# A causal mask for the row maxima, added by the matrix engine instead of the vector engine

## The chip, the core and the metric

The kernel runs on one core of a Trainium2 chip. A core has TensorE (matrix products, whose results land in the PSUM memory), VectorE (DVE), ScalarE (ACT), GpSimd (POOL) and SyncE (SP, which here only issues DMAs). Each engine works through its own queue in order, and semaphores order the engines among each other. The metric is device time in microseconds (us) for one execution.

## The reference

The computation is a transformer block: a modulated layer norm, causal attention, a second modulated layer norm and a mixture of experts with two of 16 experts for each token. The change lies in the attention alone. With B=4 sequences of L=1024 tokens, D=512 and 16 heads of 32:

```python
att = jnp.einsum('bhqd,bhkd->bhqk', q, k) * scale
causal = jnp.tril(jnp.ones((L, L), dtype=bool))
att = jnp.where(causal, att, -jnp.inf)
p = jax.nn.softmax(att, axis=-1)
y = jnp.einsum('bhqk,bhkd->bhqd', p, v)
```

The softmax needs the maximum of each row of `att` over the keys that the mask leaves.

## The kernel before, in words

Heads are worked off in 16 groups (`i`) of four heads. A group takes 24 steps, and in each step every engine has a written list of jobs. For each group the scores are computed twice. `score_rows` (line 505) makes them with the queries on the partitions, in 48 pieces of one head, one tile of 128 queries (`qt`) and up to 512 keys (`kc`), and VectorE takes each row's maximum in `maximum` (lines 844 and 847). One step has two such pieces. Of the 48 pieces, 16 (`kc < qt // 4`) lie wholly to the left of the diagonal and are 512 wide; the other 32 end at the diagonal and are 128, 256, 384 or 512 wide, 8 of each in a group and so 128 of each in the program. The maxima are turned and written as extra rows of the query operand, so that the second product, `score_columns` (lines 533 and 538), with the keys on the partitions, comes out with the maximum already taken off. Its exponential on ScalarE (line 684) goes straight into the product with V (`values`, line 556). At each of its 512 diagonal blocks of 128x128 a second matmul (line 538) adds the mask: the stationary operand is `mask_r`, the moving one the identity `ident_r`, both 32 bit wide.

For the row maxima of the 32 diagonal pieces the mask is added by VectorE itself: one custom instruction adds `later_b` (0 and -1e30, bfloat16) to the scores in PSUM, writes them back and keeps the smallest of the negated values in an accumulator, and a second instruction (`DVE_READ_ACCUMULATOR2_ANT`) writes this accumulator to `neg_max`.

Beside this, in a third of the steps, the projection of the next group runs (line 483, 12 matmuls of 384 columns for each of 8 tiles), followed by the rotation of q and k on VectorE and POOL (lines 912, 917, 1144), its transposition on TensorE (line 492) and a split in high and low parts (lines 727, 898). All these results share 7 PSUM banks, `ring`. The bank of each use is fixed by a table, and TensorE waits in `bank_free` until the bank's former use has been read: for a row-maximum piece that is the semaphore `s_max`, which line 844, or the second instruction of line 847, raises.

A matmul with a new stationary operand is two instructions of TensorE: the weight load (`PEld` in the trace) and the product (`PE`). The load of the next one may run while the product before it streams.

Of the kernel before, what the change touches and what calls it, by code (L numbers as in the profile page):

```python
# [16 lines left out]
B, L, D, H = 4, 1024, 512, 16  # L17
# [133 lines left out]
def adaln_block(nc, x, w_qkv_t, w_o_t, wg_t, bal, w1, w2, c_t, w_mod, ident, mask, rope, k_ones,  # L151
# [13 lines left out]
    with ctx:  # L165
# [14 lines left out]
        ident_r = keep("ident_r", [P, P], f32r)  # L180
        ident_f = ident_r[:, :].bitcast(f32)
# [31 lines left out]
        with ExitStack() as part:  # L213
            def sb(name, shape, dt=f32):
# [14 lines left out]
            mask_r = sb("mask_r", [P, P], f32r)  # L229
            later_b = sb("later_b", [P, QC], bf16)  # L230
# [44 lines left out]
            mask_f = h2[:, 0:P]  # L275

            ident_in_sb = x_hat[:, 0:P]

            c_in, ident_in, const_in = sem("c_in"), sem("ident_in"), sem("const_in")
            raw_w_in = [sem(f"raw_w_in{g}") for g in range(3)]  # L280
# [5 lines left out]
            mask_ready, later_ready, ident_ready, fixed_rows = (  # L286
                sem("mask_ready"), sem("later_ready"), sem("ident_ready"), sem("fixed_rows"))
# [28 lines left out]
            early_dve, early_act, early_top = sem("early_dve"), sem("early_act"), sem("early_top")  # L316
            stack_dram = nc.dram_tensor("stack_dram", [GROUPS * G, P, 4, 2 * P], f32, kind="Internal").ap()

            with nc.Block() as block:
                @block.sync  # L320
                def _(sp):
# [67 lines left out]
                    sp.dma_start(ident_in_sb, ident).then_inc(ident_in, 16)  # L389
                    load_mod(CA)  # L390
                    for step in TIMELINE:
                        if step == FIRST_STEP + 1:
                            for dst, src in ((trig[:, :, :, :, :], rope), (mask_f, mask), (k_ones_sb[:, :], k_ones),
                                             (w_gate[:, :, :], wg_t)):
                                sp.dma_start(dst, src).then_inc(const_in, 16)
# [36 lines left out]
                def _(pe):  # L432
# [63 lines left out]
                    def score_rows(i, m):  # L496
# [22 lines left out]
                    def score_columns(step):  # L519
# [7 lines left out]
                        if step == 0:  # L527
                            pe.wait_ge(mask_ready, 1)
# [1157 lines left out]
```

## Time and profile before

| what | us |
|---|---|
| median of 3 runs | 1683.36 |
| the three runs | 1679.32 to 1684.93 |
| the profiled execution, device time | 1683.36 |
| its span, first to last instruction | 1681.6 |

| engine | busy us | share of the span |
|---|---|---|
| TensorE products | 1437.2 | 85% |
| TensorE weight loads | 1052.8 | 63% |
| VectorE | 1244.7 | 74% |
| ScalarE | 835.3 | 50% |
| GpSimd | 759.4 | 45% |

The profiled execution took the same time as the median, and its span lies 1.8 us below that. The share is an average over several stages: a prologue of some 100 us with modulation and first loads, attention up to about 1255 us, then routing, the experts from about 1300 to 1600 us, and the final sum. Products are pipelined and their ends are modelled in the trace, so durations of products overlap; the distance between two starts tells what one costs. The same holds for VectorE, whose records overlap a little.

### The profile page before, as it was taken

The page shows a single profiled execution, that of the slowest core. Times are in us where ns is not written, and L with a number is a line of the kernel's source. Part 1 is how long each engine was busy: PE and PEld are TensorE (multiplying, and loading weights), DVE is VectorE, ACT ScalarE, POOL GpSimd, SP SyncE. Part 2 cuts the span into 40 slices and gives each one's busy share as a digit, 9 for nine tenths or more (in the row PEclk, how much of TensorE's full clock was granted, in tenths as well). Part 3 has the DMA queues.
Part 4 walks back from the last instruction along what each step waited for, and adds up shares of the span by engine and source line. Part 5 has one row for each costly group of instructions (what it writes and reads, how often), then busy time and mean ns, then how long its engine had stood idle before and what let it go on. Part 6 is the DMA issues. An engine that isn't in the chain of part 4 may idle for free. (4 is left out here: it accounts for less than half of the span.)

```text
span 1681.6 us, 27971 instructions
## 1 busy us (share of the span) xinstructions
PE 1437.2 (85%) x8739; PEld 1052.8 (63%) x8739; DVE 1244.7 (74%) x2931; ACT 835.3 (50%) x1418; POOL 759.4 (45%) x677
## 2 busy tenths in 40 slices
PE   5679998899999879999988999999873999999900
PEld 3557675566567655757666666775341999999800
DVE  3577777687777768777777777778758777777787
ACT  4324547534354654345466434555423666666522
POOL 2245445342434535233544433354525677777500
PEclk9899999999999989999999999999995999999955
DMA  6544443544344353424446342434644554444399
GB/s 215 176 147 150 132 144 89 163 120 151 101 132 133 100 163 113 157 84 130 119 115 179 114 151 88 120 95 148 228 161 163 163 182 156 148 143 144 119 348 382
DMA packets 128530, 255.07 MB, mean 152 GB/s; under 512 B 15633, under 2 KB 67345, under 8 KB 127905
## 3 DMA queue, kind: packets, MB, share of 16 engines
q1 hardware_dynamic: 104192, 184.46, 35.5%
q0 software_dynamic: 13952, 48.25, 8.5%
q10 hardware_dynamic: 10272, 20.97, 3.5%
q8 instruction: 57, 0.93, 0.2%
q14 instruction: 57, 0.46, 0.1%
HBM read 167.60 MB, written 86.02 MB: 151 GB/s over the span
## 5 line engine op out<-in xcount | busy, mean ns | idle before, releaser
L684 ACT ACTIVATE probs<-ring 128x1024 f32<-128x1024 f32 (+3 forms) x384 | 310.2, 811 | 197.4 <-PE ring L538 126.6
L505 PE MATMUL ring<-stack_t 96*128 96x512 f32 (+3 forms) x768 | 290.3, 402 | 19.1 <-DMA stack_t<-stack_dram 11.6
L1144 POOL TENSOR_TENSOR rope_a<-rope_a,rope_b 128x256 f32<-128x256 f32 x128 | 127.7, 998 | 347.2 <-DVE rope_b L917 340.2
L483 PE MATMUL ring<-w_parts,h_hi 128*128 128x384 f32 x1024 | 275.5, 351 | 9.3 <-DVE neg_max L847 4.0
L847 DVE CUSTOM_DVE_ANT_0 ring<-ring,later_b 128x384 f32<-128x384 f32 (+3 forms) x512 | 247.1, 496 | 23.1 <-PE ring L505 21.7
L533 PE MATMUL ring<-stack_t 128*128 128x512 f32 (+3 forms) x768 | 241.8, 372 | 22.0 <-ACT probs L684 12.1
L505 PEld LDWEIGHTS ring<-stack_t 96*128 96x128 f32 x768 | 142.1, 193 | 169.9 <-issue 69.2
L1130 POOL TENSOR_TENSOR prob_sum<-prob_sum,probs 128x1024 f32<-128x1024 f32 (+3 forms) x128 | 229.0, 1789 | 24.1 <-ACT probs L684 23.1
L483 PEld LDWEIGHTS ring<-w_parts,h_hi 128*128 128x128 f32 x1024 | 191.4, 197 | 17.4 <-issue 12.1
L844 DVE TENSOR_REDUCE neg_max<-ring 128x1 f32<-128x512 f32 x256 | 174.8, 683 | 11.8 <-PE ring L505 11.8
L483 PE MATMUL ring<-w_parts,h_lo 128*128 128x384 f32 x512 | 177.5, 347 | 0.0
L533 PEld LDWEIGHTS ring<-stack_t 128*128 128x128 f32 x768 | 141.1, 192 | 49.9 <-issue 17.8
L556 PE MATMUL y_ps<-probs,side 128*32 128x512 f32 (+3 forms) x1536 | 167.2, 508 | 2.3 <-ACT probs L684 2.3
L912 DVE TENSOR_TENSOR rope_a<-ring,trig 128x256 f32<-128x256 f32 x128 | 54.2, 424 | 146.7 <-ACT side L717 146.5
L1497 PE MATMUL up_ps<-xg_t,w_now 128*128 128x128 f32 x1280 | 157.7, 277 | 0.0
L1497 PEld LDWEIGHTS up_ps<-xg_t,w_now 128*128 128x128 f32 x1280 | 151.0, 194 | 0.1
L1558 DVE TENSOR_TENSOR w_lo<-w_sb,w_hi 128x1024 fp32r<-128x1024 f32 x80 | 98.3, 1228 | 60.8 <-ACT w_hi L1532 44.3
L717 ACT COPY side<-ring 128x128 f32<-128x128 f32 x128 | 33.7, 263 | 211.0 <-PE ring L483 210.6
L1456 POOL DMA_INDIRECT xg<-h_dram,rows_of x80 | 116.1, 1451 | 29.4 <-issue 23.8
L940 DVE TENSOR_TENSOR prob_sum<-prob_sum,probs 128x1024 f32<-128x1024 f32 (+3 forms) x128 | 124.8, 975 | 0.0
L1465 POOL DMA_INDIRECT y_dram<-side,rows_of x80 | 92.9, 1162 | 62.8 <-DVE side L1568 57.7
L580 PE MATMUL ring<-w_out,y_t 128*128 128x512 f32 x256 | 116.0, 595 | 5.9 <-DVE y_t L874 5.9
(191 smaller groups left out, 2551.0 us busy)
## 6 DMA issues: line engine op xcount, KB each, us to landing
stack_t<-stack_dram SPq DMA_DIRECT2D x384, 128.0 KB, 3.3
stack_dram<-parts SPq DMA_DIRECT2D x64, 512.0 KB, 2.7
w_parts<-w_dram SPq DMA_DIRECT2D x24, 768.0 KB, 7.1
w_sb<-y_dram SPq DMA_DIRECT2D x32, 512.0 KB, 8.4
w_sb<-w SPq DMA_DIRECT2D x22, 512.0 KB, 5.7
x_in<-x SPq DMA_DIRECT2D x32, 256.0 KB, 3.7
x<-x SPq DMA_DIRECT2D x32, 256.0 KB, 3.6
x_dram<-x SPq DMA_DIRECT2D x32, 256.0 KB, 2.9
```

The source lines that it names most:

```text
L483: mm = nc.tensor.matmul(ring[:, BANK[use], 0:384], lhs[:, c, cols], rhs[:, c, :], start=(k == 0), stop=(k == len(products) - 1))
L505: nc.tensor.matmul(ring[:, BANK[use], 0:width], stack_t[0:MROW, i % 2, 0, h, qt * P:qt * P + P], stack_t[0:MROW, i % 2, 1, h, kc * 512:kc ...
L533: mm = nc.tensor.matmul(ring[:, bank, q0:QC], stack_t[:, i % 2, 1, h, kt * P:kt * P + P], stack_t[:, i % 2, 0, h, qc * QC + q0:(qc + 1) * QC],
L556: mm = nc.tensor.matmul(y_ps[DH * h:DH * h + DH, q0:QC], v_tok[:, i % 2, kt, h, :], probs[:, (step - 1 + h // 2) % PROBS, h % 2, q0:QC], s ...
L684: nc.scalar.activation(probs[:, step % PROBS, :, q0:QC], ring[:, bank:bank + 2, q0:QC], ACT.Exp)\
L844: nc.vector.tensor_reduce(neg_max[:, which, t, h:h + 1], ring[:, BANK[use], 0:width], AX.X, ALU.max, negate=True).then_inc(s_max, 1)
L847: nc.vector.tensor_tensor_reduce(ring[:, BANK[use], 0:width], ring[:, BANK[use], 0:width], later_b[:, QC - width:QC], -1.0, 3e38, ALU.add, ...
L940: nc.vector.tensor_tensor(total[:, :, q0:QC], then[:, :, q0:QC], now[:, :, q0:QC], ALU.add)\
L1130: nc.gpsimd.tensor_tensor(total[:, :, q0:QC], then[:, :, q0:QC], now[:, :, q0:QC], ALU.add)\
L1144: nc.gpsimd.tensor_tensor(rope_a[:, t % 2, :], rope_a[:, t % 2, :], rope_b[:, :], ALU.add)\
L1456: pool.indirect_dma_start(out=xg[:, s % 4, :], out_offset=None, in_=h2_dram, in_offset=bass.IndirectOffsetOnAxis(ap=rows_of[:, 1, s:s + 1] ...
L1497: mm = nc.tensor.matmul(up_ps[:, j, f * P:f * P + P], w1_now[:, j, c, f * P:f * P + P], xg_t[:, j, c, :], start=(c == 0), stop=(c == C - 1))
```

## The change

The mask for the row maxima is added on TensorE. After each of the 32 diagonal pieces of a group, `score_rows` issues a second matmul into the last 128 columns, with the identity as stationary and the mask as moving operand, and only this one tells VectorE that the piece is ready. VectorE then takes all 48 maxima with the plain `tensor_reduce`. Both masks (this one and its transpose, for `score_columns`) and the identity for them are bfloat16 now, so the 512 mask matmuls that were there have other operands too. The identity for transpositions is loaded by DMA straight into its place and is no longer copied on VectorE. Some semaphores are told apart or merged.

```diff
-        ident_r = keep("ident_r", [P, P], f32r)
-        ident_f = ident_r[:, :].bitcast(f32)
+        ident_f = keep("ident_f", [P, P])
...
-            mask_r = sb("mask_r", [P, P], f32r)
-            later_b = sb("later_b", [P, QC], bf16)
+            masks_b = sb("masks_b", [P, 2, P], bf16)
+            ident_b = sb("ident_b", [P, P], bf16)
...
-                    sp.dma_start(ident_in_sb, ident).then_inc(ident_in, 16)
+                    sp.dma_start(ident_f[:, :], ident).then_inc(ident_in, 16)
...
                         width = min((qt + 1) * P - kc * 512, 512)
+                        diagonal = kc == qt // 4
...
+                        if i == 0 and m == 0:
+                            pe.wait_ge(masks_ready, 2)
                         bank_free(use)
-                        nc.tensor.matmul(ring[:, BANK[use], 0:width],
-                                         stack_t[0:MROW, i % 2, 0, h, qt * P:qt * P + P],
-                                         stack_t[0:MROW, i % 2, 1, h, kc * 512:kc * 512 + width],
-                                         start=True, stop=True).then_inc(s_ps, 1)
+                        mm = nc.tensor.matmul(ring[:, BANK[use], 0:width],
+                                              stack_t[0:MROW, i % 2, 0, h, qt * P:qt * P + P],
+                                              stack_t[0:MROW, i % 2, 1, h, kc * 512:kc * 512 + width],
+                                              start=True, stop=not diagonal)
+                        if diagonal:
+                            mm = nc.tensor.matmul(ring[:, BANK[use], width - P:width], ident_b[:, :],
+                                                  masks_b[:, 0, :], start=False, stop=True)
+                        mm.then_inc(s_ps, 1)
...
-                                mm = nc.tensor.matmul(ring[:, bank, q0:q0 + P], mask_r[:, :],
-                                                      ident_r[:, :], start=False, stop=True)
+                                mm = nc.tensor.matmul(ring[:, bank, q0:q0 + P], ident_b[:, :],
+                                                      masks_b[:, 1, :], start=False, stop=True)
...
-                    pe.wait_ge(ident_ready, 1)
+                    pe.wait_ge(ident_in, 16)
...
-                        if kc < qt // 4:
-                            nc.vector.tensor_reduce(neg_max[:, which, t, h:h + 1], ring[:, BANK[use], 0:width], AX.X,
-                                                    ALU.max, negate=True).then_inc(s_max, 1)
-                        else:
-                            nc.vector.tensor_tensor_reduce(ring[:, BANK[use], 0:width], ring[:, BANK[use], 0:width],
-                                                           later_b[:, QC - width:QC], -1.0, 3e38, ALU.add, ALU.min,
-                                                           accum_out=neg_max[:, which, t, h:h + 1]).then_inc(s_max, 1)
+                        nc.vector.tensor_reduce(neg_max[:, which, t, h:h + 1], ring[:, BANK[use], 0:width], AX.X, ALU.max,
+                                                negate=True).then_inc(s_max, 1)
...
-                    nc.vector.memset(later_b[:, 0:QC - P], 0.0).then_inc(later_ready, 1)
...
-                    dve.wait_ge(mod_step, 1)
-                    nc.vector.tensor_copy(ident_r[:, :], ident_in_sb).then_inc(ident_ready, 1)
...
                             dve.wait_ge(const_in, 64)
-                            nc.vector.tensor_copy(mask_r[:, :], mask_f).then_inc(mask_ready, 1)
-                            nc.vector.tensor_copy(later_b[:, QC - P:QC], mask_f).then_inc(later_ready, 1)
+                            nc.vector.tensor_copy(masks_b[:, :, :], masks_f).then_inc(masks_ready, 1)
+                            nc.vector.tensor_copy(ident_b[:, :], ident_f[:, :]).then_inc(masks_ready, 1)
...
+    masks = np.ascontiguousarray(np.stack([later, later.T], 1))
```

On TensorE, where the row pieces (line 505) are 384 and 512 wide and the column pieces (533, with the mask 538) lie on the diagonal, the queue before reads:

```order
L505 MATMUL ring<-stack_t 128x384 [waits exp_ready]
L533 MATMUL ring<-stack_t 128x384 [waits s_max]
L538 MATMUL ring<-ident_r,mask_r 128x128
L533 MATMUL ring<-stack_t 128x384
L538 MATMUL ring<-ident_r,mask_r 128x128
L505 MATMUL ring<-stack_t 128x512 [waits rope_terms]
L492 MATMUL ring<-ident_r,rope_a 128x128 [waits exp_ready,roped]
```

The same place after the change, where the lines are numbered 505 and 510 (row piece and its new mask), 535 and 540 (column piece and mask), 489 (transposition):

```order
L505 MATMUL ring<-stack_t 128x384 [waits exp_ready]
L510 MATMUL ring<-masks_b,ident_b 128x128
L535 MATMUL ring<-stack_t 128x384 [waits s_max]
L540 MATMUL ring<-masks_b,ident_b 128x128
L535 MATMUL ring<-stack_t 128x384
L540 MATMUL ring<-masks_b,ident_b 128x128
L505 MATMUL ring<-stack_t 128x512 [waits rope_terms]
L489 MATMUL ring<-ident_f,rope_a 128x128 [waits exp_ready,roped]
```

One matmul has come in behind the diagonal piece; nothing else has moved, and no wait was added or taken here. The row piece of 512 columns left of the diagonal gets none.

On VectorE, at the corresponding place of the first group, the maxima before are pairs of an instruction (`ISA`, line 847) and the read of its accumulator, behind the rotation (912, 917) and a sum of the exponentials (940), and ahead of the split in parts (898):

```order
L912 TENSOR_TENSOR rope_a<-ring,trig 128x256
L917 TENSOR_TENSOR rope_b<-ring,trig 128x8x16 x2
L940 TENSOR_TENSOR prob_sum<-prob_sum,probs 128x2x256
L847 ISA ring,neg_max<-ring,later_b 128x384
L847 ISA neg_max 128x1
L847 ISA ring,neg_max<-ring,later_b 128x384
L847 ISA neg_max 128x1
L847 ISA ring,neg_max<-ring,later_b 128x512
L847 ISA neg_max 128x1
L898 TENSOR_TENSOR parts<-ring,parts 128x2x128
```

After the change (841 is the maximum, 905 and 910 the rotation, 933 the sum, 891 the split):

```order
L905 TENSOR_TENSOR rope_a<-ring,trig 128x256
L910 TENSOR_TENSOR rope_b<-ring,trig 128x8x16 x2
L933 TENSOR_TENSOR prob_sum<-prob_sum,probs 128x2x256
L841 TENSOR_REDUCE neg_max<-ring 128x1 x3
L891 TENSOR_TENSOR parts<-ring,parts 128x2x128
```

Each pair has become one instruction in the same place of the queue.

## Rows read from the trace of the kernel before

**Rows 1.** Windows, the stretch of attention; columns in its first line.
```profile
core 0: us, PE busy (x) PEld busy (x) DVE busy (x) ACT busy (x) POOL busy (x), PEclk, DMA share, GB/s
100.00:1255.00 1155.00, 1067.58 (x6295) 727.96 (x6293) 866.74 (x2287) 571.83 (x955) 500.51 (x448) 0.98 0.44 133
```

**Rows 2.** Lines by form, VectorE: count | busy us, mean ns | idle before.
```profile
L844 DVE TENSOR_REDUCE neg_max<-ring 128x1 f32<-128x512 f32 x256 | 174.8, 683 | 11.8 <-PE ring L505 11.8
L847 DVE CUSTOM_DVE_ANT_0 ring<-ring,later_b 128x512 f32<-128x512 f32 x128 | 88.2, 697 | 0.7 <-PE ring L505 0.4
L847 DVE DVE_READ_ACCUMULATOR2_ANT neg_max<- 128x1 f32 x512 | 71.6, 140 | 0.0
```

**Rows 3.** Timeline, VectorE, 825.5 to 831 us: start us, us, engine, line, operation.
```profile
825.51 0.68 DVE L847 CUSTOM_DVE_ANT_0 ring<-ring,later_b 128x512 f32<-128x512 f32 x1
826.12 0.14 DVE L847 DVE_READ_ACCUMULATOR2_ANT neg_max<- 128x1 f32 x1
826.12 0.68 DVE L844 TENSOR_REDUCE neg_max<-ring 128x1 f32<-128x512 f32 x1
826.72 0.68 DVE L847 CUSTOM_DVE_ANT_0 ring<-ring,later_b 128x512 f32<-128x512 f32 x1
...
830.55 0.33 DVE L847 CUSTOM_DVE_ANT_0 ring<-ring,later_b 128x128 f32<-128x128 f32 x1
830.80 0.14 DVE L847 DVE_READ_ACCUMULATOR2_ANT neg_max<- 128x1 f32 x1
830.80 0.17 DVE L858 TENSOR_TENSOR neg_all<-neg_max 128x16 f32<-128x16 f32 x1
```

**Rows 4.** Timeline, TensorE matmuls without a mask between, 806 us.
```profile
806.07 0.51 PE L483 MATMUL ring<-w_parts,h_hi 128*128 128x384 f32 x2
806.41 0.33 PE L483 MATMUL ring<-w_parts,h_lo 128*128 128x384 f32 x1
```

**Rows 5.** Timeline, TensorE matmuls with masks between, 816 us.
```profile
815.90 0.22 PE L538 MATMUL ring<-ident_r,mask_r 128*128 128x128 f32 x1
815.96 0.39 PE L533 MATMUL ring<-stack_t 128*128 128x384 f32 x1
816.19 0.22 PE L538 MATMUL ring<-ident_r,mask_r 128*128 128x128 f32 x1
```

**Rows 6.** Timeline, TensorE weight loads, 845 us.
```profile
844.72 0.19 PEld L538 LDWEIGHTS ring<-ident_r,mask_r 128*128 128x128 f32 x1
844.83 0.19 PEld L533 LDWEIGHTS ring<-stack_t 128*128 128x128 f32 x1
844.94 0.19 PEld L538 LDWEIGHTS ring<-ident_r,mask_r 128*128 128x128 f32 x1
```

**Rows 7.** Lines by form, TensorE weight loads, float32 and bfloat16.
```profile
L538 PEld LDWEIGHTS ring<-ident_r,mask_r 128*128 128x128 f32 x512 | 98.8, 193 | 1.4
L1296 PEld LDWEIGHTS tok_ps<-sel_id,sel_row 128*128 128x128 bf16 x64 | 6.2, 122 | 16.9 <-DVE sel_row L1392 12.5 <-POOL sel_id L1314 4.2
```

**Rows 8.** Waits of the weight loads, 100 to 1255 us: us, times, longest.
```profile
PEld ring L505 <- ACT probs L684: 35.5, 52, 0.8
PEld ring L492 <- POOL rope_a L1144: 34.8, 60, 1.8
...
PEld ring L505 <- DVE neg_max L847: 12.6, 18, 0.8
...
PEld ring L533 <- DVE neg_max L847: 5.7, 12, 2.0
...
PEld ring L483 <- DVE neg_max L847: 2.5, 4, 1.0
PEld ring L505 <- DMA stack_t<-stack_dram: 0.8, 1, 0.8
```

**Rows 9.** Timeline, TensorE, its first matmuls.
```profile
9.22 1.94 PE L610 MATMUL y_ps<-probs,c_wide 128*32 128x512 f32 x8 [9.22 <-DVE ident_r L1047]
11.39 1.08 PE L610 MATMUL ring<-prob_sum,c_wide 128*32 128x512 f32 x4 [0.23 <-DMA prob_sum<-w_mod]
```

More of the change, by code:

```diff
@@ L148, with adaln_block @@
 MB_S, MB_C = 0, 1
-def adaln_block(nc, x, w_qkv_t, w_o_t, wg_t, bal, w1, w2, c_t, w_mod, ident, mask, rope, k_ones,
+def adaln_block(nc, x, w_qkv_t, w_o_t, wg_t, bal, w1, w2, c_t, w_mod, ident, masks, rope, k_ones,
                 counts, tok_ids, earlier_t, out):
@@ L274, in adaln_block @@
             mod_sign, mod_size = mod_b[:, 1, :], h2[:, :]
-            mask_f = h2[:, 0:P]
-            ident_in_sb = x_hat[:, 0:P]
+            masks_f = h2[:, 0:2 * P].rearrange("p (k n) -> p k n", k=2)
             c_in, ident_in, const_in = sem("c_in"), sem("ident_in"), sem("const_in")
-            raw_w_in = [sem(f"raw_w_in{g}") for g in range(3)]
+            raw_w_in = [sem(f"raw_w_in{g}") for g in range(G)]
             w_split_hi, w_split = sem("w_split_hi"), sem("w_split")
@@ L315, in adaln_block @@
             PIECES = 6
-            early_dve, early_act, early_top = sem("early_dve"), sem("early_act"), sem("early_top")
+            early_dve, early_act, early_max, early_at = (
+                sem("early_dve"), sem("early_act"), sem("early_max"), sem("early_at"))
             stack_dram = nc.dram_tensor("stack_dram", [GROUPS * G, P, 4, 2 * P], f32, kind="Internal").ap()
@@ L392, in _ @@
                         if step == FIRST_STEP + 1:
-                            for dst, src in ((trig[:, :, :, :, :], rope), (mask_f, mask), (k_ones_sb[:, :], k_ones),
+                            for dst, src in ((trig[:, :, :, :, :], rope), (masks_f, masks), (k_ones_sb[:, :], k_ones),
                                              (w_gate[:, :, :], wg_t)):
@@ L781, in load_raw_w @@
                             act.wait_ge(w_split, 3)
-                        act.dma_start(raw_w[g], w_qkv_t[:, :, 384 * g:384 * g + 384]).then_inc(raw_w_in[min(g, 2)], 16)
+                        act.dma_start(raw_w[g], w_qkv_t[:, :, 384 * g:384 * g + 384]).then_inc(raw_w_in[g], 16)
                     def high_weights(g):
-                        act.wait_ge(raw_w_in[min(g, 2)], 32 if g == 3 else 16)
+                        act.wait_ge(raw_w_in[g], 16)
                         if g >= 2:
@@ L994, in early_gate @@
                             for t in range(6 * (n - 3), 6 * (n - 2)):
[L995 removed]
+                                nc.vector.max(top[:, t, :], score[:, t, :]).then_inc(early_max, 1)
                         elif 7 <= n < 11:
                             if n == 7:
[L998 removed]
+                                dve.wait_ge(early_max, EARLY_TILES)
                             for t in range(6 * (n - 7), 6 * (n - 6)):
[L1000 removed]
+                                nc.vector.max_index(top_at[:, t, :], top[:, t, :], score[:, t, :]).then_inc(early_at, 1)
                     def low_weights(g):
@@ L1651, in _constants @@
     earlier = np.triu(np.ones((P, P), np.float32), 1)
-    return dict(ident=ident, mask=later, rope=rope, k_ones=k_ones, counts=rows(P),
+    return dict(ident=ident, masks=masks, rope=rope, k_ones=k_ones, counts=rows(P),
                 tok_ids=tok_ids, earlier_t=earlier)
```

14 lines of the change are left out of this document (2 added, 12 removed).

## The prediction

> **What bounds the kernel now.** I read the shares of the engines first, then the stretch of attention alone, then what the records of the two engines in question cost in their queues, and last the waits of TensorE. The change acts between 100 and 1255 us of the profiled execution (device time 1683.4 us, span 1681.6 us, the same as the median of the runs, so a sum made on this trace can be added to the median as it stands). There TensorE's products are busy for 1067.6 of 1155 us, 92%, its weight loads for 728.0 us, 63%, and VectorE for 866.7 us, 75%; the granted clock is 0.98, the 2.4 GHz level nearly throughout [rows 1]. No engine is full, so the share alone doesn't tell who sets the time. The waits do: the weight loads, which go ahead of the products, stood still for something other than TensorE's own queue 258 times in this stretch, 180.8 us together (the sum of 18 rows of the view, of which the first and the last are shown among [rows 8]). The largest are ScalarE's exponentials and POOL's rotation. For the other 974 us or so, 84%, TensorE went from one matmul to the next with nothing to wait for. TensorE bounds this stretch most of the time, and it takes turns with short waits on chains through the other engines.
>
> **VectorE's side: what is removed.** Line 847 is 512 pairs. Going by the records, the change is a large relief: at 512 columns the custom instruction takes 697 ns and the read of the accumulator 140 ns, the plain reduction 683 ns [rows 2], so 0.154 us less, and times 512 that is 79 us. The starts tell otherwise. The custom instruction that starts at 825.51 is followed by the read at 826.12, and the next reduction starts at the same 826.12. So the pair holds the queue for 0.61 us, and the reduction, from 826.12 to 826.72, for 0.60 us [rows 3]. The narrow one is the same picture: 830.55 to 830.80, and the read and the next instruction again start together. The 0.14 us of the read lie beside the next instruction and cost the queue nothing. What is saved at 512 columns is 0.01 us each, and at narrower widths, which the plain reduction has no row for, I take the same, since the custom form falls with its width as a stream does (0.61 to 0.25 us). 512 x 0.01 is 5 us of VectorE's queue, and VectorE isn't what is waited for most. As bounds: 0 and 72 us (512 x 0.14, if the read did hold the queue); I take the row with the starts, 5 us, of which next to nothing reaches the end.
>
> What does come earlier is the message. `s_max` was raised by the read, 0.61 + 0.14 = 0.75 us after the start; now it comes with the reduction's end, 0.68 us, so 0.07 us earlier. TensorE's weight loads were released by line 847 in 18 + 12 + 4 = 34 waits [rows 8], so this gives back 34 x 0.07 = 2 us.
>
> The Trainium skill weighs this otherwise. In "Perfetto Trace Analysis", section "Identifying the Most-Contended Engine", it says that for VectorE occupancy is a fair measure, that for TensorE the weight loads' busy share is the one to look at and not the products', and that the most contended engine is to be relieved first. By that VectorE (75%) would be the bound and TensorE (63%) have room, and the change would be faster; the trace speaks against it only through the starts of [rows 3]. What that would be worth is the first rival below.
>
> **TensorE's side: what is added.** 512 matmuls come in, each of 128 columns with a load of its own. The mask matmuls that are already there (line 538) have the same shape and show the price. Without a mask between, two products of 384 columns and the start of the third lie 0.34 us apart, 0.17 us each [rows 4]. With masks between, mask to mask is 0.29 us, at 815.90 and 816.19 [rows 5]. So one mask costs 0.12 us at the rounding of these rows. Its product streams for only 0.06 us (815.90 to 815.96), but the next product's weights begin to load only when the mask's product has started, and a load takes 0.11 us: loads that come one right behind the other start at 844.72, 844.83 and 844.94 [rows 6]. So behind a short product the load shows, and the mask costs one load, 0.11 us. I take 0.11. The bounds are 0.06 us (the stream alone) and 0.12 us.
>
> That holds for the 384 masks that come behind a piece of 256, 384 or 512 columns: 384 x 0.11 = 42 us. The 128 behind a piece of 128 columns depend on a thing that the trace doesn't show. A piece of 128 columns is paced by the load behind it, 0.11 us. If the load of the bfloat16 identity were as long as a float32 one, a mask would again cost 0.11 us. If it hides behind the 0.06 us of the piece, the mask costs 0.06 us. The only bfloat16 loads in numbers are those of line 1296, recorded at 122 ns against 193 ns for float32 [rows 7], so they are shorter, and I take the second: 128 x 0.06 = 8 us. Together 50 us of TensorE's queue (bounds 512 x 0.06 = 31 us and 512 x 0.12 = 61 us).
>
> The same shorter load helps the 512 mask matmuls of `score_columns`, though only at the 128 that follow a piece of 128 columns, 0.05 us each, 6 us; behind wider pieces the load was hidden already.
>
> The Trainium skill has a rule for this load. "TensorE: Matmul & The Clock Gate", section "Weight-path perf modes", has the loads read two bfloat16 weights at a time when all 128 are loaded and the type isn't float32. By it the load would take half of the float32 one and the net addition be 50 - 6 = 44 us of queue; without it the sum would be 512 x 0.11 = 56 us and no gain in `score_columns`.
>
> **How much of it reaches the end.** A mask that stands ahead of a wait can vanish in it, if what is waited for doesn't itself hang on TensorE's work behind that mask. There are 258 waits for 512 masks, and the waits are 0.7 us long on average (180.8 / 258), which is more than a mask or two. If each wait swallowed one mask, half of them would remain, 0.5. If none did, it would be all, 1. The waits for the exponentials and for the rotation are chains that begin at TensorE (column product, exponential; projection, copy, rotation, POOL), so masks ahead of these chains' start are not swallowed, and I take 0.6, nearer the lower end since the waits are four times as long in sum as the masks. So 0.6 x 50 = 30 us added, 0.6 x 6 = 4 us given back in `score_columns`, and 2 us by the earlier message: 24 us.
>
> **What else moves.** The row piece's message to VectorE comes one mask later, 0.06 us of stream. VectorE waits for it seldom, and this is in the 0.6. The copy of the identity is gone, and TensorE's first matmul waited for it (9.22 us), but the second group of the same kind waits for a DMA that lands at 11.39 us [rows 9], which hides this; 0. The mask's DMA is twice as large, and VectorE copies 256 and 128 columns instead of twice 128, long before the first row piece; 0. The clock stays: TensorE has more to do, not less. Outside attention nothing changes.
>
> The sum is 1683.4 + 24 = 1707 us.
>
> **Rivals.**
>
> VectorE sets the pace, and the change is faster. For it: 75% busy, and eleven of the 18 rows of waits name VectorE, 76.3 us together in 85 waits. If the read did cost its 0.14 us in the queue, VectorE would be rid of 79 us of 867, and it would be ahead of TensorE where it now lags. Then about half of the 76.3 us would go (the other half would be held by ScalarE or POOL), 38 us, against 26 us net of masks: 1683 - 38 + 26 = 1671 us. It decides from a cost of the read of about 0.1 us in the queue. Against it: the equal starts in [rows 3].
>
> The masks vanish. For it: 180.8 us of waits for 50 us of masks, weight loads busy for only 63%. Each mask would be swallowed by a later wait, and what is left is about 0.1 x 50 less the 2 us: 1686 us, no change that can be told. Against it: in the first 8 of a group's 24 steps both row pieces are diagonal, and in the others one, so most waits would have to swallow two masks and more, and the two longest chains begin at TensorE.
>
> All of it shows. For it: the products leave only 8% of the stretch idle [rows 1]. With float32-like loads this is 56 us less 2 us of earlier messages and a little swallowed: 1733 us. It also stands for a price that the change from one operand type to the other might have, for which the trace has no row.
>
> **How the numbers follow.** The forecast of 1707 us (own range 1692 to 1722) gets 0.60, VectorE's rival 0.11, the vanishing masks 0.14, the full price 0.15. A measurement of this kernel can tell about 0.3%, 5 us, from no change. Faster by more than that: VectorE's rival, 0.11. Within it: the vanishing masks, 0.14. Slower: forecast and full price, 0.75. The range runs from 1684 to 1730 us: it leaves out the faster rival (0.11) and the upper part of the full price (0.07).
>
> **What the changed kernel's profile would show.** The distance from a diagonal row piece to the matmul behind its mask should be 0.11 us more than without. Weight loads of `ident_b` should be shorter than 193 ns in the record, and behind a 128-wide piece mask to mask should be 0.17 us rather than 0.22. VectorE's busy time should fall by some 75 us in the records, while its starts show the same 0.60 us for each maximum of 512 columns. TensorE's waits for ScalarE and POOL should be shorter by roughly 20 us in sum, the part swallowed. The end of attention should be later by about 24 us and all stages behind it as long as before. The prediction is wrong if attention ends earlier, which would speak for VectorE's queue, or if the new masks stand in the trace with a distance far from 0.11 us.

## The result

The changed kernel takes 1713.0 us (median, 1707.4 to 1718.4), the kernel before 1682.5 us; the ratio is 1.0175, with a 95% interval of 1.015 to 1.020. By the ratio that is some 29 us slower (the medians differ by 31), where 24 us were forecast (1707 us, range 1684 to 1730). Run again later beside other kernels, it gave 1.0158 (1.0131 to 1.0186). Its profiled execution was one of its fastest, 1702.9 us with a span of 1701.1 us, so differences taken from this one trace come out smaller than the medians.

The head of its profile:

```profile
span 1701.1 us, 28478 instructions
PE 1470.9 (86%) x9251; PEld 1037.1 (61%) x9251; DVE 1226.5 (72%) x2417; ACT 835.5 (49%) x1418; POOL 760.5 (45%) x677
```

TensorE has 512 more matmuls and VectorE 514 instructions less. Where the time went is seen from the exponentials of ScalarE, which run from the start of attention to its end. The row of their line gives the least, median and greatest duration in ns and the first and last start in us. First the kernel before:

```profile
L684 ACT ACTIVATE probs<-ring x384: 365/916/1044, 111.2 to 1228.2; 128x1024 f32<-128x1024 f32 x96, 128x768 f32<-128x768 f32 x32, 128x512 f32<-128x512 f32 x32, 128x256 f32<-128x256 f32 x32
```

Then the changed kernel:

```profile
L686 ACT ACTIVATE probs<-ring x384: 365/918/1043, 109.2 to 1246.6; 128x1024 f32<-128x1024 f32 x96, 128x768 f32<-128x768 f32 x32, 128x512 f32<-128x512 f32 x32, 128x256 f32<-128x256 f32 x32
```

From first to last start, 1117.0 us have become 1137.4 us, 20.4 us more, where the spans differ by 19.5 us. The prologue is 2 us shorter and the rest about 1 us longer; attention holds the whole loss. Windows of just that stretch (columns as in [rows 1]), before and after:

```profile
110.00:1229.00 1119.00, 1039.78 (x6165) 710.80 (x6164) 845.04 (x2242) 566.13 (x941) 490.07 (x432) 0.98 0.44 133
```

```profile
109.00:1247.00 1138.00, 1071.71 (x6639) 696.36 (x6639) 827.00 (x1758) 566.22 (x940) 490.84 (x431) 0.99 0.43 130
```

VectorE lost only 18 us of busy time, and by the records it was to be 75. VectorE's lines by form say why the rest isn't there, first a line of the kernel before, then two of the changed kernel:

```profile
L847 DVE CUSTOM_DVE_ANT_0 ring<-ring,later_b 128x128 f32<-128x128 f32 x128 | 37.7, 298 | 13.1 <-PE ring L505 13.0
```

```profile
L841 DVE TENSOR_REDUCE neg_max<-ring 128x1 f32<-128x512 f32 x384 | 257.1, 683 | 17.3 <-PE ring L505 16.0 <-PE ring L510 0.5
L841 DVE TENSOR_REDUCE neg_max<-ring 128x1 f32<-128x128 f32 x128 | 36.3, 285 | 21.3 <-PE ring L510 20.0
```

The reduction of 128 columns takes 285 ns against 298 for the custom instruction, and the 140 ns of the accumulator's read had lain beside the next instruction, where busy time counts them once [rows 2, 3].

What the masks cost TensorE is in the distance between starts. The timeline of the changed kernel's products, at a place with pieces of 384 columns:

```profile
823.65 0.34 PE L535 MATMUL ring<-stack_t 128*128 128x384 f32 x1
823.82 0.23 PE L540 MATMUL ring<-masks_b,ident_b 128*128 128x128 bf16 x1
823.87 0.42 PE L535 MATMUL ring<-stack_t 128*128 128x384 f32 x1
824.13 0.23 PE L540 MATMUL ring<-masks_b,ident_b 128*128 128x128 bf16 x1
824.17 0.47 PE L505 MATMUL ring<-stack_t 96*128 96x512 f32 x1
```

and of its weight loads there:

```profile
823.48 0.19 PEld L535 LDWEIGHTS ring<-stack_t 128*128 128x128 f32 x1
823.82 0.10 PEld L540 LDWEIGHTS ring<-masks_b,ident_b 128*128 128x128 bf16 x1 [0.16 <-issue]
823.83 0.20 PEld L535 LDWEIGHTS ring<-stack_t 128*128 128x128 f32 x1
824.12 0.10 PEld L540 LDWEIGHTS ring<-masks_b,ident_b 128*128 128x128 bf16 x1
824.13 0.20 PEld L505 LDWEIGHTS ring<-stack_t 96*128 96x128 f32 x1
```

Mask to mask is 0.31 us here (824.13 less 823.82), where [rows 5] had 0.29. The second view shows what is new. The bfloat16 load is short, recorded at 0.10 us instead of 0.19, but it starts at 823.82, when the product before it has streamed, and only 0.01 us ahead of the next float32 load. Before, the mask's load ran beside that product. This holds for every mask: all 1024 mask loads of the changed kernel start 3 to 5 ns ahead of their own product, while the 512 of the kernel before start 55 ns or more ahead of theirs (147 ns at the median). Over all masks between two column pieces the median distances are, in ns:

| columns of the piece | before | changed kernel |
|---|---|---|
| 512 | 342 | 356 |
| 384 | 285 | 301 |
| 256 | 231 | 244 |
| 128 | 222 | 188 |

A product of 384 columns without a mask takes 0.174 us [rows 4], so a mask behind it costs 0.127 us, and it is the same behind 256 and 512; behind 128 columns, which go at 0.11 us alone [rows 6], it costs 0.078 us. For the 512 new masks that is 384 x 0.127 + 128 x 0.078 = 59 us of TensorE's queue, and for the 512 old ones 384 x 0.015 - 128 x 0.034 = 1 us more.

These prices are read at column pieces. At the row pieces themselves the changed kernel can be laid beside the one without the new matmuls (below), where nothing waits: the product right behind the mask starts 0.045 us later, and the one behind that 0.12 us later after a piece of 256, 384 or 512 columns and 0.07 us later after one of 128 (medians). The first number is too small for a price, because a product's record can start while its weights still load: at 824.17 the load has run since 824.13, and a load takes 0.11 us. The second gives 57 us for the 512 masks, near the 59.

TensorE's waits in that stretch (other engines' work only, sums of the view) went from 168.7 us in 250 waits to 151.1 us in 223. The rows that stand first, of the changed kernel:

```profile
PEld ring L505 <- ACT probs L686: 35.9, 53, 0.8
PEld ring L489 <- POOL rope_a L1134: 21.3, 48, 1.2
PEld ring L505 <- DVE neg_max L841: 20.8, 28, 0.8
```

The wait for the rotation was 31.2 us between 110 and 1229 us (34.8 us in the longer window of [rows 8]) and is 21.3 us; masks between the projection and the transposition have filled it. Line 505 waits for the exponentials as long as it did (35.5 and 35.9 us); all waits for ScalarE together went from 66.2 to 60.6 us.

### The profile page after: what moved, and what is told of

Same layout as the page of the kernel before. It is cut to its first block and busy times, and to the rows that moved or that the text cites. A ratio compares the mean times of both kernels' runs of the same rounds, so it can differ in the third digit from the quotient of the medians.

```text
span 1701.1 us, 28478 instructions
## 1 busy us (share of the span) xinstructions
PE 1470.9 (86%) x9251; PEld 1037.1 (61%) x9251; DVE 1226.5 (72%) x2417; ACT 835.5 (49%) x1418; POOL 760.5 (45%) x677
## 5 line engine op out<-in xcount | busy, mean ns | idle before, releaser
L841 DVE TENSOR_REDUCE neg_max<-ring 128x1 f32<-128x512 f32 (+3 forms) x768 | 402.8, 550 | 50.6 <-PE ring L510 32.1
L505 PE MATMUL ring<-stack_t 96*128 96x512 f32 (+3 forms) x768 | 301.0, 413 | 19.9 <-DMA stack_t<-stack_dram 11.5
L535 PE MATMUL ring<-stack_t 128*128 128x512 f32 (+3 forms) x768 | 253.7, 398 | 16.8 <-ACT probs L686 10.3
L505 PEld LDWEIGHTS ring<-stack_t 96*128 96x128 f32 x768 | 147.9, 197 | 166.2 <-issue 64.1
L1120 POOL TENSOR_TENSOR prob_sum<-prob_sum,probs 128x1024 f32<-128x1024 f32 (+3 forms) x128 | 230.0, 1797 | 26.5 <-ACT probs L686 25.2
L480 PEld LDWEIGHTS ring<-w_parts,h_hi 128*128 128x128 f32 x1024 | 183.1, 194 | 8.0 <-issue 7.6
L535 PEld LDWEIGHTS ring<-stack_t 128*128 128x128 f32 x768 | 145.2, 200 | 32.1 <-issue 12.6
L1548 DVE TENSOR_TENSOR w_lo<-w_sb,w_hi 128x1024 fp32r<-128x1024 f32 x80 | 98.3, 1229 | 61.1 <-ACT w_hi L1522 61.0
L510 PE MATMUL ring<-masks_b,ident_b 128*128 128x128 bf16 x512 | 120.1, 235 | 0.0
```

Of the source, the lines that this page charges most:

```text
L480: mm = nc.tensor.matmul(ring[:, BANK[use], 0:384], lhs[:, c, cols], rhs[:, c, :], start=(k == 0), stop=(k == len(products) - 1))
L505: mm = nc.tensor.matmul(ring[:, BANK[use], 0:width], stack_t[0:MROW, i % 2, 0, h, qt * P:qt * P + P], stack_t[0:MROW, i % 2, 1, h, kc * 51 ...
L510: mm = nc.tensor.matmul(ring[:, BANK[use], width - P:width], ident_b[:, :], masks_b[:, 0, :], start=False, stop=True)
L535: mm = nc.tensor.matmul(ring[:, bank, q0:QC], stack_t[:, i % 2, 1, h, kt * P:kt * P + P], stack_t[:, i % 2, 0, h, qc * QC + q0:(qc + 1) * QC],
L841: nc.vector.tensor_reduce(neg_max[:, which, t, h:h + 1], ring[:, BANK[use], 0:width], AX.X, ALU.max, negate=True).then_inc(s_max, 1)
L1120: nc.gpsimd.tensor_tensor(total[:, :, q0:QC], then[:, :, q0:QC], now[:, :, q0:QC], ALU.add)\
```

## The experiments

The theory at this point: the masks cost 60 us of TensorE's queue, because the load behind a mask's short product shows and the mask's own bfloat16 load isn't hidden either, and about half of it reaches the end. VectorE's saving is next to nothing. The rivals: VectorE's queue sets the pace after all; the loads are cheaper, as predicted, and the loss has another source.

**The 32 bit type for all masks.**

```diff
-            masks_b = sb("masks_b", [P, 2, P], bf16)
-            ident_b = sb("ident_b", [P, P], bf16)
+            masks_b = sb("masks_b", [P, 2, P], f32r)
+            ident_b = sb("ident_b", [P, P], f32r)
```

> The changed kernel with the masks and their identity in the 32 bit type that the kernel before used; everything else as changed. Mask to mask around a column piece was 342, 285, 231, 222 ns before (512, 384, 256, 128 columns) and is 356, 301, 244, 188 ns after: the trace after shows the bfloat16 load starting only when the product before it has streamed, and the next float32 load 6 ns behind it. Theory (the bfloat16 load isn't hidden, so a mask costs 0.13 us of queue): the 512 new masks cost 512 x 0.11 = 56 us of queue against some 59 + 1 us now, so the time is 1 to 4 us below the changed kernel, about 1710. Rival (the step of the prediction: a bfloat16 load is cheaper): 56 us of queue against 44, so 6 to 8 us above the changed kernel, about 1720.

Measured: 1713.3 us, ratio 1.0182 (1.016 to 1.0204). The timeline shows the old distance, 0.29 us from mask to mask at 384 columns:

```profile
839.82 0.22 PE L540 MATMUL ring<-masks_b,ident_b 128*128 128x128 f32 x1
839.88 0.39 PE L535 MATMUL ring<-stack_t 128*128 128x384 f32 x1
840.11 0.22 PE L540 MATMUL ring<-masks_b,ident_b 128*128 128x128 f32 x1
```

So a 32 bit mask costs its 0.11 us and 512 of them 56 us: the type accounts for 3 us of the 59, and the rest is the load behind a short product, which the prediction had read right. The time is that of the changed kernel. The rival wanted 6 to 8 us more, the theory 1 to 4 us less; the intervals, each some 4 us to a side, don't separate these, so it was run again beside the changed kernel (below).

**Only the column masks in bfloat16.**

```diff
...
-            mask_r = sb("mask_r", [P, P], f32r)
+            mask_r = sb("mask_r", [P, P], bf16)
+            ident_b = sb("ident_b", [P, P], bf16)
...
-                                                      ident_r[:, :], start=False, stop=True)
+                                                      ident_b[:, :], start=False, stop=True)
...
```

> The kernel before, only the 512 masks of score_columns in bfloat16. Theory (load not hidden): 384 x 0.014 us more and 128 x 0.034 us less, 1 us of queue, so no change from the kernel before, 1682 to 1684. Rival (cheaper load): 6 us of queue less, 3 to 4 us faster, 1679.

Measured: 1679.7 us, ratio 0.9986 (0.9972 to 1.0). A gain of 2 us, by the interval between none and 5. The distances are those of the changed kernel (361, 302, 245, 187 ns), so the theory's sum of the queue was right, yet the time leans to the rival's side. The masks behind 128 columns, which became shorter, may weigh more than the others. The last experiment follows this up.

**VectorE's part alone.**

```diff
-                        if kc < qt // 4:
-                            nc.vector.tensor_reduce(neg_max[:, which, t, h:h + 1], ring[:, BANK[use], 0:width], AX.X,
-                                                    ALU.max, negate=True).then_inc(s_max, 1)
-                        else:
-                            nc.vector.tensor_tensor_reduce(...)
+                        nc.vector.tensor_reduce(neg_max[:, which, t, h:h + 1], ring[:, BANK[use], 0:width], AX.X,
+                                                ALU.max, negate=True).then_inc(s_max, 1)
```

> The kernel before, with the plain reduction for all row maxima and no mask in them at all; the maximum then runs over some keys past the diagonal, which leaves out part of the computation of the row maxima (the softmax is only shifted). This is VectorE's part of the change alone. Theory (the accumulator's read is free in VectorE's queue): only the message is 0.07 us earlier and 5 us of queue are saved, so 1 to 5 us faster than before, 1678 to 1681. Rival (the read holds the queue and VectorE sets the pace): 16 to 38 us faster, 1645 to 1666.

Measured: 1681.1 us, ratio 0.9992 (0.9979 to 1.0005). The rival wanted 16 to 38 us. VectorE's part of the change is worth 1.3 us, by the interval between a loss of 0.8 and a gain of 3.5. TensorE's waits for the row maxima didn't get shorter here (25.2 us in the kernel before, 26.9 us in this one), so the 2 us of the earlier message aren't shown.

**The custom instruction for all maxima.**

```diff
-                        if kc < qt // 4:
-                            nc.vector.tensor_reduce(...)
-                        else:
-                            nc.vector.tensor_tensor_reduce(ring[:, BANK[use], 0:width], ring[:, BANK[use], 0:width],
-                                                           later_b[:, QC - width:QC], -1.0, 3e38, ALU.add, ALU.min,
+                        later = later_b[:, QC - width:QC] if kc == qt // 4 else later_b[:, 0:1].to_broadcast([P, width])
+                        nc.vector.tensor_tensor_reduce(ring[:, BANK[use], 0:width], ring[:, BANK[use], 0:width],
+                                                       later, -1.0, 3e38, ALU.add, ALU.min,
```

> The kernel before, with the custom instruction and its accumulator read for all 768 row maxima (a zero operand, broadcast, for the 256 pieces left of the diagonal): 256 more reads. Theory (the read is free): 0 to 3 us slower than before, 1682 to 1686; VectorE's busy time in the records up by 256 x 0.14 = 36 us and the distance between starts still 0.61 us. Rival (the read costs its 0.14 us): 18 to 36 us slower, 1700 to 1719.

Measured: 1684.6 us, ratio 1.001 (0.9995 to 1.0025): 1.7 us for 256 more reads, by the interval between -0.8 and 4, where the rival wanted 18 to 36. The line by form and four instructions of the timeline:

```profile
L844 DVE DVE_READ_ACCUMULATOR2_ANT neg_max<- 128x1 f32 x768 | 108.0, 141 | 0.0
826.74 0.69 DVE L844 CUSTOM_DVE_ANT_0 ring<-ring,later_b 128x512 f32<-128x512 f32 x1
827.34 0.14 DVE L844 DVE_READ_ACCUMULATOR2_ANT neg_max<- 128x1 f32 x1
827.34 0.73 DVE L844 CUSTOM_DVE_ANT_0 ring<-ring,later_b 128x512 f32<-128x512 f32 x1
827.99 0.14 DVE L844 DVE_READ_ACCUMULATOR2_ANT neg_max<- 128x1 f32 x1
```

108 us of reads, up by 36, and the read and the next instruction again start together. The engine's busy time as a whole rose by 10 us (1244.7 to 1254.5) and not by the 36 that the expectation named, as overlapping records count once. The custom instruction right behind a read takes 0.73 us, and its own read comes 0.65 us after its start (827.99) instead of 0.60, so a read costs up to 0.05 us in such a row and not 0.14. VectorE's rival has fallen with both runs.

**The changed kernel without the new matmuls.**

```diff
-                        if diagonal:
-                            mm = nc.tensor.matmul(ring[:, BANK[use], width - P:width], ident_b[:, :],
-                                                  masks_b[:, 0, :], start=False, stop=True)
```

> The changed kernel without the 512 row masks (this part of the computation of the maxima is left out), all else as changed. It takes the new matmuls away alone. Theory: the row masks are the whole loss and more, so it ends at the kernel before or up to 5 us below it, 1677 to 1682, which is 31 to 36 us below the changed kernel. Rival (part of the loss comes from the new type of the column masks or from the order of messages): it stays 5 us or more above the kernel before.

Measured: 1679.4 us, ratio 0.9973 (0.996 to 0.9986). The new matmuls are the whole loss: 1.0175 less 0.9973 is 34 us (31 us with the 1.0158 of the second measurement), 0.53 to 0.58 of the 59 us of queue; with the noise of either ratio, some 5 us, it can be anything from 0.45 to 0.65. Everything else in the change together is a gain of some 4 us. Its window of attention shows the rest of the account (1113.4 us from the first exponential to the last):

```profile
109.00:1224.00 1115.00, 1035.15 (x6162) 669.24 (x6161) 824.13 (x1759) 566.50 (x941) 492.50 (x432) 0.98 0.44 133
```

```profile
PEld ring L505 <- ACT probs L683: 35.5, 52, 0.8
PEld ring L489 <- POOL rope_a L1131: 31.9, 57, 1.3
PEld ring L532 <- ACT probs L683: 16.1, 29, 1.7
```

Its waits are 171.2 us in 250, against 151.1 in 223 with the masks: 20 us were swallowed, half of them by the rotation (31.9 to 21.3). This trace and the changed kernel's differ by 24 us, so 15 of the 59 us are in neither. Laid beside each other product by product, the changed kernel's trace has distances that are 49 us longer in sum and others that are 25 us shorter. So some 10 us of the masks lengthen no distance, which is what a mask directly ahead of a wait would do, and the waits of this view hold 20 of the 25 us.

**The new masks twice.**

```diff
                         if diagonal:
-                            mm = nc.tensor.matmul(ring[:, BANK[use], width - P:width], ident_b[:, :],
-                                                  masks_b[:, 0, :], start=False, stop=True)
+                            for again in range(2):
+                                mm = nc.tensor.matmul(ring[:, BANK[use], width - P:width], ident_b[:, :],
+                                                      masks_b[:, 0, :], start=False, stop=again == 1)
```

> The changed kernel with each of the 512 row masks added twice (the sum of masks is then -2e30 above the diagonal, which changes no maximum). It doubles the suspected cost. A second mask behind the first streams 128 columns (0.05 us) and loads ident_b again (some 0.035 us, not hidden), so 0.09 us and 45 us of TensorE's queue. Theory (about half of what is added in the queue reaches the end, as 59 us gave 30): 20 to 28 us above the changed kernel, 1733 to 1741. Rival (waits are used up by the first masks, all shows now): 45 us, about 1758. Rival (it is swallowed): under 10 us.

Measured: 1725.8 us, ratio 1.026 (1.024 to 1.0279), 14 us above the changed kernel (17 us above its second measurement) and less than the 20 expected at least. The size of the doubled cost was wrong. In the timeline two masks (one row, x2) and the start of the next piece are 0.10 us apart:

```profile
827.85 0.29 PE L511 MATMUL ring<-masks_b,ident_b 128*128 128x128 bf16 x2
827.95 0.70 PE L536 MATMUL ring<-stack_t 128*128 128x512 f32 x2
```

With one mask it is 0.04 to 0.05 us (823.82 to 823.87 above). So the second costs 0.056 us and not 0.09, 29 us of queue in all, and 14 to 17 us of that reached the end, about half again, with 5 us of noise. The weight loads of the same place show why the price was wrong:

```profile
827.85 0.12 PEld L511 LDWEIGHTS ring<-masks_b,ident_b 128*128 128x128 bf16 x2
827.92 0.30 PEld L536 LDWEIGHTS ring<-stack_t 128*128 128x128 f32 x2
```

Both loads of the identity lie within 0.12 us. In all 512 places the second one starts 10 to 23 ns after the first mask's product and at least 55 ns ahead of its own. So the same bfloat16 load that waits for a float32 product runs beside a bfloat16 one. Line 1296 in the routing, whose products are bfloat16 throughout, shows it too: 48 of its 64 loads start 80 ns or more ahead of their own product. The expectation's share held, its "not hidden" didn't.

**120 columns of the identity.**

```diff
-                            mm = nc.tensor.matmul(ring[:, BANK[use], width - P:width], ident_b[:, :],
+                            mm = nc.tensor.matmul(ring[0:120, BANK[use], width - P:width], ident_b[:, 0:120],
```

> The changed kernel, its row masks with 120 of the 128 columns of the stationary identity (the maxima of the last 8 queries of each tile go without the mask; the column masks are as changed). Theory (a bfloat16 load of all 128 columns is a faster kind that can't run beside the product before it, and one of fewer columns is the ordinary kind that can): the load of line 510 starts some 0.1 us after the one before it instead of 6 ns ahead of the one behind it, the distance piece to piece falls by 0.015 us behind the wide pieces, 384 x 0.015 = 6 us of queue, 2 to 4 us of time, 1708 to 1711. Rival (any bfloat16 load beside a float32 product must wait): the load starts as late as now, and it takes no less time than the changed kernel.

The trace settles the mechanism. The weight loads:

```profile
822.24 0.19 PEld L505 LDWEIGHTS ring<-stack_t 96*128 96x128 f32 x1 [0.84 <-ACT probs L686]
822.35 0.13 PEld L510 LDWEIGHTS ring<-masks_b,ident_b 128*120 128x120 bf16 x1
822.47 0.19 PEld L535 LDWEIGHTS ring<-stack_t 128*128 128x128 f32 x1
822.81 0.10 PEld L540 LDWEIGHTS ring<-masks_b,ident_b 128*128 128x128 bf16 x1 [0.15 <-issue]
822.82 0.20 PEld L535 LDWEIGHTS ring<-stack_t 128*128 128x128 f32 x1
```

The load of 120 columns starts 0.11 us after the one before it, beside the product, and takes 0.13 us in the record; that of all 128 (line 540) still takes 0.10 us and waits for the product to end. Compared place by place, the product behind a row piece of 384 columns and its mask starts 16 ns earlier at the median. The Trainium skill tells of two kinds of load ("TensorE: Matmul & The Clock Gate", section "Weight-path perf modes"): the fast one needs all 128 columns and a type that isn't float32, and reads several weights at once. The trace agrees with both conditions: 120 columns here, and the 32 bit type in the first experiment, give back the load that starts ahead. It adds that such a load doesn't run beside a float32 product ahead of it: in the changed kernel the next load starts within 60 ns behind the mask's in 874 of 997 cases between 100 and 1250 us, before in none of 512. In nearly all of the other 123 (117) the weight loads stood idle between the two.

In time it was 1707.8 us, ratio 1.0152 (1.0135 to 1.0169), measured without the changed kernel beside it.

**The kinds of load side by side.**

> The changed kernel as it is, on the same chip as the three others of this call, so that the kinds of load can be compared. Every theory: 1.017 times the kernel before.

> The changed kernel with 120 columns in the stationary operand of the row masks (the last 8 queries of each tile go without the mask in their maxima), beside the changed kernel. Theory (the load of all 128 bfloat16 columns can't run beside the product before it, that of 120 can): 2 to 5 us below the changed kernel of this call. Rival (the difference seen between separate calls was the chip): no difference.

> The changed kernel with masks and identity in the 32 bit type, beside the changed kernel. Theory (mask costs 0.11 us instead of 0.128 us behind wide pieces, 0.11 instead of 0.075 us behind 128 wide ones; 1024 masks): queue 112.6 us against 116.5 us, so 0 to 3 us below the changed kernel. The prediction's step (bfloat16 load hidden): 12 us of queue more, 6 to 8 us above it.

Measured on one chip: the changed kernel 1.0158 (1.0131 to 1.0186), with 120 columns 1.0165 (1.014 to 1.0189), with 32 bit masks 1.0172 (1.0147 to 1.0197). The three can't be told apart, and the gain of the 120 columns didn't come again. So the kind of load changes the distances in the trace as told, but less in time than this can measure (each interval is some 4 us to a side). It also means that the 6 to 8 us which the prediction's sum would give for 32 bit masks aren't excluded by much: the two measurements lie 1 and 2 us above the changed kernel, with some 6 us of noise for such a difference. What excludes the hidden bfloat16 load is the trace.

**The column masks taken away.** This is e3 and, on top of it, the edit below, so the kernel also leaves out the causal mask within the diagonal blocks:

```diff
-                                                  start=True, stop=not diagonal)
-                            if diagonal:
-                                mm = nc.tensor.matmul(ring[:, bank, q0:q0 + P], mask_r[:, :],
-                                                      ident_r[:, :], start=False, stop=True)
+                                                  start=True, stop=True)
```

> The kernel of e3 (before, plain maxima without a mask), and without the 512 masks of score_columns too (the causal mask inside diagonal blocks is left out). It takes 512 x 0.11 = 56 us of TensorE's queue away from a place that ScalarE's exponentials wait for, with the type of before. Theory (half of what goes in the queue reaches the end): 25 to 30 us below e3, 1651 to 1656. Rival (column masks lie on the chain to the exponentials and count in full): 45 to 56 us below, 1625 to 1636.

Measured: 1665.6 us, ratio 0.9891 (0.9873 to 0.9909), 17 us below e3 for 56 us of queue, a share of 0.30 and less than both theories said. The waits close this account: from the first exponential to the last they are 208.7 us in 299 here, against 170.8 in 253 in e3, 38 us more, and 56 less 38 is 18. What is taken away from a queue that often waits turns into waiting. So the share isn't one constant of the kernel: it was 0.5 for row masks added and 0.3 for column masks removed. That it falls the less TensorE has to do fits with this but isn't shown, since the two kinds of mask also stand at different places.

**bfloat16 only where it is shorter.** For the 128 column masks that follow a piece of 128 columns; `ident_h` is the upper half of each word of the 32 bit identity, which is the same identity in bfloat16:

```diff
+        ident_h = ident_r[:, :].bitcast(bf16)[:, 1:2 * P:2]
...
+                                narrow = QC - q0 == P
+                                mm = nc.tensor.matmul(ring[:, bank, q0:q0 + P],
+                                                      later_b[:, QC - P:QC] if narrow else mask_r[:, :],
+                                                      ident_h if narrow else ident_r[:, :], start=False, stop=True)
```

> The kernel before, with bfloat16 operands only for those 128 column masks that follow a piece of 128 columns; the other 384 stay 32 bit. By the distances of the traces it takes the gain (128 x 0.034 = 4.4 us of queue) without the loss (384 x 0.015 us). Theory (queue times a half): 2 us below the kernel before, 1680 to 1682. Rival (the gain of e2, 0.14%, came from something else): no difference or slower.

Measured: 1679.9 us, ratio 0.9984 (0.9969 to 0.9998). The distances in its trace are those meant: 342, 285, 231 and 187 ns. It computes everything, and its interval lies just below the kernel before (by 0.3% at the far end, by nothing at the near one). It can't be told apart from e2 (0.9986), which has the loss of 384 x 0.015 us behind wide pieces too; at a share of one half that would be 3 us, hardly more than the noise of either. So that masks behind 128 columns weigh more isn't shown.

The kernels without row masks (e3, e6) are no candidates. The softmax can be shifted by any number in exact arithmetic, but with the maximum over keys past the diagonal, within the diagonal block, one row (of the first sequence; the scores are worked out by the reference's formulas for these inputs) is shifted by 91.3, whose exponential is 2e-40 and below the normal range of float32.

## Why the prediction came out right, and where it didn't

**What bounds.** That TensorE bounds attention most of the time, in turns with short waits, held: what was added to its queue came out at about half (0.5 to 0.6), and what was taken from VectorE's at next to nothing.

**VectorE's side.** Taking the starts and not the durations was the right reading. 5 us of queue, next to none of it at the end, and 2 us for the earlier message were forecast; e3 gives 1.3 us (-0.8 to 3.5), and e4 the reverse. Its waits for the maxima didn't fall, so what that small gain comes from stays open. The forecast of 75 us less busy time in the records was wrong (18 us less, in the whole span as in attention), since records that overlap count once in busy time; it was in contradiction with the reading of the starts and should have been seen.

**The price of a mask.** 0.11 us was taken behind wide pieces and 0.06 us behind 128 columns, 50 us in all; it is 0.127 and 0.078, 59 us. The step that failed is the bfloat16 load that "hides behind the 0.06 us of the piece". All 1024 such loads wait for the float32 piece to stream; only behind a bfloat16 product did one run ahead (the second masks). For the same reason the 6 us that `score_columns` was to gain are a loss of 1 us in the sum of the queue. Net of both, 60 us stood in the place of 44. The signs told ahead for this step split: the load is shorter, as said; 128-wide, mask to mask came to 0.19 us and not 0.17; and the distance behind wide pieces grew, which no part of the prediction had. The sign for the row pieces, 0.11 us more to the matmul behind the mask, came out as 0.045 us for the first matmul and 0.12 us for the second.

**The share.** 0.6 was taken and 0.53 to 0.58 measured. This was argued from the count of waits, and that it fits so well is partly luck: it is 0.3 for the column masks. The 1707 us are near the 1713 for a second reason of that kind: the price was too low and the share a little too high. With the right price, 0.6 x 60 - 2 would have given 1717 us. The waits for ScalarE and POOL were to shorten by roughly 20 us and did by 15 us, 10 of them for the rotation; those of line 505 for exponentials swallowed nothing.

**What else moves.** Outside attention next to nothing changed, as said: the prologue is 2 us shorter. From 1267 to 1591 us in the old trace and 1286 to 1610 in the new one the engines' busy times agree to 1 us.

**The rivals.** VectorE's (0.11) is refuted by e3 and e4. The vanishing masks (0.14) by e6. The full price (0.15) was nearer to the truth in the price (56 us for 60) and farther in the share.

## What to carry to other kernels

The price of an instruction is the distance between starts with and without it, taken over two or three instructions, as the first start behind it can mislead (0.045 us for a mask that cost 0.12). An instruction that a record shows at 140 ns can be nearly free, and a mask that cost 56 ns behind another mask cost 127 behind a wide float32 piece, because of the loads on both sides. Here work moved from an engine that waits to one that is waited for was a loss, and about half of what was added to a queue that is mostly busy came out at the end. Before operands are made smaller on TensorE, look at whether their weight loads were hidden: here the shorter load, which waited for a float32 product, gained only behind a product shorter than the old load (222 to 188 ns) and lost behind the others.

## What the hardware showed beyond what was expected

A load of 128 bfloat16 columns waited for the float32 product before it (start 0.29 us after the load before it and 6 ns ahead of the next, in 260 cases between two column pieces), and one of 120 columns did not (0.11 us), though it took longer in its own record (138 ns against 99). That wait goes by the product ahead: behind a float32 product it was there in all 1024 cases of the changed kernel, behind a bfloat16 mask in none of 512 in the kernel with doubled masks, where the load started 10 to 23 ns into that product. And the changed kernel's own runs spread with the granted clock: over 37 executions from 1702.9 us at 0.946 to 1721.7 us at 0.938. The same kernel's two profiled executions show it in attention, 1137 us at a granted clock of 0.99 between 100 and 1255 us, and 1145 us at 0.97. What makes the clock fall more often in one execution than in another wasn't tried.
